# Loose groups of three tiles in a graph kernel, and attribute gathers beside the sorting

## The edit

Loose tiles go in groups of 3 instead of 4: 149 groups, 5 of them in the head (15 tiles instead of 64) and 12 in each iteration (36 tiles instead of 32), placed ahead of six of the eight legs. The head converts two steps of the table per group. Gathered rows and their indices have six buffers (18 tiles instead of 16); attributes and selections keep four, of 3 tiles (12 instead of 16). The last quarter of a sheaf's scatter matmuls (`strike`) is done one sheaf later. Ranking and ordering become one block, sheaf by sheaf, and GpSimd gathers the attributes of the first 24 of 48 units (8 tiles each) in it, 2 more in the block after it, and the other 22 in `_arrange`.

```diff
-LOOSE = -(-(EDGE_TILES - SHEAVES * LOT + NODE_TILES - 1) // GROUP)
-LBLOCKS = -(-LOOSE * GROUP // P)
+BUNCH = 3
+DRAWS = 6
+DEEP = 4
+LOOSE = -(-(EDGE_TILES - SHEAVES * LOT + NODE_TILES - 1) // BUNCH)
+LBLOCKS = -(-LOOSE * BUNCH // P)
 LCOLS = LBLOCKS * P
-HALF = 4
-BODY = 2 * HALF
-LEAD = LOOSE - SHEAVES * HALF
+PLACES = (0, 1, 3, 4, 5, 7)
+PER = len(PLACES)
+BODY = 2 * PER
+LEAD = LOOSE - SHEAVES * PER
 QUEUE = SHEAVES * LOT
...
+UNIT = 8
+SHELVES = 4
+AHEAD = 24
+BESIDE = 2
 TURN = 5
+assert 2 * LEAD == (NODE_TILES + 1) // TURN
...
+            def order(i):
+                e.wait_ge(c.scattered.sem, c.scattered.at(i + 1))
+                e.wait_ge(c.drawn.sem, c.drawn.at(i - 3))
+                for a in range(LOT):
+                    last = e.matmul(ordered_ps[:, i % 4, 0:3 * LOT], hots[i % 2][:, a, :],
+                                    loads[i % 2][:, a, :, :].rearrange("p v x -> p (v x)"),
+                                    start=a == 0, stop=a == LOT - 1)
+                last.then_inc(c.lined.sem, 1)
...
                 last.then_inc(c.spent.sem, 1)
+                if i > 0:
+                    order(i - 1)
+            order(SHEAVES - 1)
...
+                sums, x = upto_s[i % 2], score
+                e.wait_ge(c.spent.sem, c.spent.at(i + 1))
+                e.wait_ge(c.chunked.sem, c.chunked.at(i - 1))
+                step(lambda: e.tensor_tensor_scan(sums[:, 0:half], ones, ps[:, 2, 0:half], 0.0, ALU.mult, ALU.add))
+                e.tensor_tensor_scan(sums[:, half:cells], ones, ps[:, 3, 0:half], sums[:, half - 1:half],
+                                     ALU.mult, ALU.add).then_inc(c.summed.sem, 1)
+                e.wait_ge(c.summed.sem, c.summed.at(i + 1))
+                e.tensor_tensor(x.rearrange("p (k x) -> p k x", k=2), ps[:, 0:2, 0:half],
+                                sums.rearrange("p (k x) -> p k x", k=2), ALU.add).then_inc(c.added.sem, 1)
                 if i + 1 < SHEAVES:
                     belong(i + 1)
-                sums, got, x = upto_s[i % 2], ps[:, i % 2, :, :], score[i % 2]
-                e.wait_ge(c.spent.sem, c.spent.at(i + 1))
-                e.wait_ge(c.chunked.sem, c.chunked.at(i - 1))
-                step(lambda: e.tensor_tensor_scan(sums[:, 0:half], ones, got[:, 2, 0:half], 0.0, ALU.mult, ALU.add))
-                e.tensor_tensor_scan(sums[:, half:cells], ones, got[:, 3, 0:half], sums[:, half - 1:half],
-                                     ALU.mult, ALU.add).then_inc(c.summed.sem, 1)
-                e.wait_ge(c.summed.sem, c.summed.at(i + 1))
-                step(lambda: e.tensor_tensor(x.rearrange("p (k x) -> p k x", k=2), got[:, 0:2, 0:half],
-                                             sums.rearrange("p (k x) -> p k x", k=2), ALU.add))
+                e.wait_ge(c.added.sem, c.added.at(i + 1))
                 step(lambda: e.tensor_tensor(x, x, member[i % 2], ALU.mult))
-                e.tensor_reduce(lots(rank, i), x.rearrange("p (s a) -> p a s", a=LOT), AX.X, ALU.add
-                                ).then_inc(c.added.sem, 1)
-            e.wait_ge(c.added.sem, c.added.at(SHEAVES))
-            step(lambda: e.tensor_copy(whole_q, rank))
-            step(lambda: e.tensor_scalar(whole_q, whole_q, 7, None, ALU.arith_shift_right))
-            step(lambda: e.tensor_copy(high, whole_q))
-            step(lambda: e.scalar_tensor_tensor(low, high, -float(P), rank, ALU.mult, ALU.add))
-    for g in (c.hot, c.spent, c.chunked, c.summed, c.added):
+                step(lambda: e.tensor_reduce(lots(rank, i), x.rearrange("p (s a) -> p a s", a=LOT), AX.X, ALU.add))
+                step(lambda: e.tensor_copy(lots(whole_q, i), lots(rank, i)))
+                step(lambda: e.tensor_scalar(lots(whole_q, i), lots(whole_q, i), 7, None, ALU.arith_shift_right))
+                step(lambda: e.tensor_copy(lots(high, i), lots(whole_q, i)))
+                step(lambda: e.scalar_tensor_tensor(lots(low, i), lots(high, i), -float(P), lots(rank, i),
+                                                    ALU.mult, ALU.add))
+                e.wait_ge(c.lined.sem, c.lined.at(i - 1))
+                step(lambda: e.tensor_tensor(tile_hot, wide(lots(high, i), LOT, LOT), deep(number[:, 0:LOT], LOT, LOT),
+                                             ALU.is_equal))
+                for v, values_v in enumerate(values):
+                    e.tensor_tensor(loads[i % 2][:, :, v, :], tile_hot, wide(lots(values_v, i), LOT, LOT), ALU.mult
+                                    ).then_inc(c.keyed.sem, 1)
+                e.wait_ge(c.keyed.sem, c.keyed.at(3 * i + 3))
+                e.tensor_tensor(hots[i % 2], wide(lots(low, i), LOT, P), deep(c.iota[:, :], LOT, P), ALU.is_equal
+                                ).then_inc(c.scattered.sem, 1)
+                if i >= 2:
+                    name(i - 2)
+            for i in range(SHEAVES - 2, SHEAVES):
+                name(i)
+
+        @block_.gpsimd
+        def _(e):
+            for unit in range(AHEAD):
+                if unit % 2 == 0:
+                    e.wait_ge(c.close.sem, c.close.at(unit // 2 + 1))
+                _fetch(c, e, unit, unit, shelves)
+
+        @block_.sync
+        def _(e):
+            _stow(c, e, 0, AHEAD, shelves)
...
+            for k in range(BESIDE):
+                _fetch(c, e, AHEAD + k, k, shelves)
...
+def _fetch(c, e, unit, k, shelves):
+
+    b = k % SHELVES
+    if k >= SHELVES:
+        e.wait_ge(c.stowed[b].sem, c.stowed[b].at(16 * (k // SHELVES)))
+    for a in range(UNIT):
+        at = unit * UNIT + a
+        e.indirect_dma_start(shelves[b][:, a, :], None, c.attr,
+                             bass.IndirectOffsetOnAxis(ap=c.edgeS[:, at:at + 1], axis=0)).then_inc(c.fetched[b].sem, 16)
+
+
+def _stow(c, e, first, count, shelves):
+
+    per = LOT // UNIT
+    for k in range(count):
+        b, unit = k % SHELVES, first + k
+        e.wait_ge(c.fetched[b].sem, c.fetched[b].at(16 * UNIT * (k // SHELVES + 1)))
+        e.dma_start(c.sorted_attr[unit // per, :, unit % per * UNIT:(unit % per + 1) * UNIT, :], shelves[b]
+                    ).then_inc(c.stowed[b].sem, 16)
+    for b in range(min(SHELVES, count)):
+        e.wait_ge(c.stowed[b].sem, c.stowed[b].at(16 * len(range(b, count, SHELVES))))
...
+def _arrange(c, first, shelves):
+
+    count = QUEUE // UNIT - first
...
+                _fetch(c, e, first + k, k, shelves)
...
-    flat = c.gbuf.rearrange("p a b x -> p (a b x)")
-    r.gbuf = flat[:, 0:RING * GROUP * width].rearrange("p (a b x) -> p a b x", a=RING, b=GROUP)
-    ring = c.ebuf.rearrange("p a b x -> p (a b x)")
-    r.near = [ring[:, k * 512:(k + 1) * 512].bitcast(I16) for k in range(2)]
+    tile, at = BUNCH * P, DRAWS * BUNCH * P
+    r.gbuf = c.rings[:, 0:DRAWS * BUNCH * width].rearrange("p (a b x) -> p a b x", a=DRAWS, b=BUNCH)
+    r.ebuf = c.rings[:, at:at + DEEP * tile].rearrange("p (a b x) -> p a b x", a=DEEP, b=BUNCH)
+    r.sel = c.rings[:, at + DEEP * tile:at + 2 * DEEP * tile].rearrange("p (a b x) -> p a b x", a=DEEP, b=BUNCH)
...
     def legs_of(i, h, m):
-        if m == HALF - 1:
-            return [(*later(i, h), k) for k in range(2)] if exists(*later(i, h)) else []
-        return [(i, h, 2 * m + 2 + k) for k in range(2)]
+        here = {0: (3,), 1: (4,), 2: (5, 6), 3: (7,)}.get(m)
+        if here is not None:
+            return [(i, h, k) for k in here]
+        return [(*later(i, h), k) for k in ((0,) if m == 4 else (1, 2))] if exists(*later(i, h)) else []
...
-                if real(i, n):
-                    index(i, n)
-                    select(i, n)
+                if real(i, n + DRAWS - 1):
+                    index(i, n + DRAWS - 1)
+                if real(i, n + DEEP - 1):
+                    select(i, n + DEEP - 1)
...
-                for m in range(HALF):
-                    scatter(i, h * HALF + m)
-                    gather(i, h, m)
-                    if m and exists(*earlier(i, h)):
-                        strike(*earlier(i, h), m - 1)
-                if exists(*earlier(i, h)):
-                    strike(*earlier(i, h), batches - 1)
+                for k in range(LEGS):
+                    if k in PLACES:
+                        scatter(i, h * PER + PLACES.index(k))
+                    if k % 2 == 0:
+                        hop = hops_of(i, h, k // 2)
+                    leg(i, h, k, hop[k % 2 * LEG:(k % 2 + 1) * LEG])
+                    if k == 1 and exists(*older(i, h)):
+                        strike(*older(i, h), batches - 1)
+                    if k in (3, 5, 7) and exists(*earlier(i, h)):
+                        strike(*earlier(i, h), (k - 3) // 2)
...
-                prior = earlier(i, h)
-                for m in range(HALF):
-                    n = h * HALF + m
+                for m in range(PER):
+                    n = h * PER + m
                     if edge and real(i, n + 2):
                         join(i, n + 2)
-                    if fresh and not initial(i, h, m):
```

(165 more changed lines are left out.)

121 lines of the change are left out of this document (62 added, 59 removed).

## What the kernel has to compute

```python
h = jax.nn.relu(gcn_conv(x, W1, b1)); L0 = gcn_conv(h, W2, b2)      # norm[e] * h[src], summed by dst
aggregated = jax.ops.segment_sum(x[src], dst, num_segments=625)     # L1
for l in range(5):                                                  # L2
    m = jax.nn.relu(h[src] + edge_attr)
    agg = jax.ops.segment_sum(m, dst, num_segments=n)
    z = h + agg
    z = jax.nn.relu(_bn(z @ W1[l] + b1[l], bn1_g[l], bn1_b[l])) @ W2[l] + b2[l]
    z = _bn(z, bn_g[l], bn_b[l])
    ...
    h = z + h
# L3: two attention convolutions over the same edges
```

## Baseline

| | us |
|---|---|
| median of 3 runs | 9735.48 |
| lowest to highest | 9730.08 to 9742.45 |
| the profiled execution | 9730.9 |
| its span | 9729.0 |

### One profiled run, no edit

One profiled execution on the slowest core, in us unless ns is written; L12 is line 12 of the kernel. 1 busy time (PEld: TensorE's weight loads), 2 busy tenths in 40 slices (PEclk: granted clock), 3 DMA queues, 4 the chain that ended last, 5 costly groups with the idle time before them and its releaser, 6 DMA issues. The chain is left out here.

```text
span 9729.0 us, 248016 instructions
## 1 busy us (share of the span) xinstructions
PE 6675.1 (69%) x61765; PEld 5735.6 (59%) x61771; DVE 5549.5 (57%) x14642; ACT 4712.9 (48%) x12464; POOL 5775.6 (59%) x5865
## 2 busy tenths in 40 slices
PE   4367758869910499599599699689856666556664
PEld 1265546659810388488488488488545555445554
DVE  6746655545510366566566566556636666656667
ACT  3023334344310455555555555555457766466674
POOL 0026667757657765466466366366277776477773
PEclk8558979969955699799799799799868888778887
DMA  1016644435423577477377477477356665466673
GB/s 38 4 34 184 189 110 131 125 111 144 115 87 108 160 227 208 126 228 222 114 225 227 110 223 230 108 224 227 92 168 195 196 190 158 117 177 192 190 204 98
DMA packets 1219139, 1512.22 MB, mean 155 GB/s; under 512 B 206349, under 2 KB 806577, under 8 KB 1199462
## 3 DMA queue, kind: packets, MB, share of 16 engines
q1 hardware_dynamic: 1010758, 1056.08, 34.7%
q0 software_dynamic: 207968, 451.45, 18.6%
HBM read 1277.16 MB, written 229.67 MB: 155 GB/s over the span
## 5 line engine op out<-in xcount | busy, mean ns | idle before, releaser
L1923 POOL DMA_INDIRECT rings<-rows_key,idx x2688 | 2616.0, 973 | 1668.4 <-ACT idx L1936 839.4
L1193 POOL DMA_INDIRECT bigDEF<-rows_key_value,idx x1664 | 1647.3, 990 | 690.0 <-issue 658.2
L2050 PE MATMUL wide<-bigDEF,bigC 128*128 128x128 bf16 (+2 forms) x32256 | 1713.7, 214 | 304.1 <-DMA bigC<-sheaf_hots 186.6
L2050 PEld LDWEIGHTS wide<-bigDEF,bigC 128*128 128x128 bf16 x32256 | 1639.2, 99 | 376.5 <-issue 330.0
L2015 PE MATMUL part<-rings 128*128 128x128 f32 (+1 forms) x7168 | 1095.3, 302 | 1081.8 <-ACT rings L1951 718.7
L2015 PEld LDWEIGHTS part<-rings 128*128 128x128 f32 (+1 forms) x7168 | 1002.8, 198 | 1179.6 <-issue 1044.3
L2158 DVE TENSOR_TENSOR bigDEF<-bigDEF,part 128x128 f32 (+1 forms) x3584 | 1018.3, 284 | 769.1 <-PE part L2015 248.1
L1936 ACT COPY idx<-pairs 128x4 int32 (+1 forms) x896 | 168.3, 190 | 2491.6 <-PE part L2015 1933.4
L1943 ACT ACTIVATE rings<-iota,pairs 128x128 f32<-128x128 f32 x3584 | 1143.9, 390 | 3.4
L1923 POOL DMA_INDIRECT rings<-rows_hidden,idx x896 | 863.4, 964 | 413.4 <-issue 250.9
L1309 PE MATMUL part<-bigB,rings 128*128 x3328 | 670.8, 363 | 371.0 <-ACT rings L1220 246.7
(11 more groups left out here) (424 smaller groups left out, 10072.6 us busy)
## 6 DMA issues: line engine op xcount, KB each, us to landing
bigC<-sheaf_hots SPq DMA_DIRECT2D x1152, 256.0 KB
rings<-in_attr SPq DMA_DIRECT2D x2240, 64.0 KB
bigC<-sheaf_attr SPq DMA_DIRECT2D x120, 1024.0 KB
walk_value<-bigDEF SPq DMA_DIRECT2D x416, 256.0 KB
rings<-walk_value SPq DMA_DIRECT2D x416, 256.0 KB
rings<-sheaf_steps SPq DMA_DIRECT2D x192, 256.0 KB
sheaf_hots<-bigC SPq DMA_DIRECT2D x192, 256.0 KB
bigB<-sheaf_hots SPq DMA_DIRECT2D x192, 256.0 KB
```

What stands on the lines that cost most here:

```text
L1193: e.indirect_dma_start(gbuf[:, g, r, :], None, table, bass.IndirectOffsetOnAxis(ap=c.idx[:, g, r:r + 1], axis=0)).then_inc(c.gathered[g].s ...
L1923: e.indirect_dma_start(gbuf[:, n % RING, r, 0:width], None, table, bass.IndirectOffsetOnAxis(ap=c.idx[:, n % RING, r:r + 1], axis=0)).then ...
L2050: last = e.matmul(to, hot, terms, start=x < LOT and x % batch == 0 and j == 2, stop=x >= MARCH - LOT, skip_group_check=True)
```

## Expected

Bounds: GpSimd's lone attribute gathers, the sorting (VectorE, then TensorE), and passes with gather-paced heads and TensorE-bound bodies. Savings of 265 + 240 + 40 + 50 = 595 us gave 9140 us, 8 in 10 between 9050 and 9330.

## Timing with the edit

The kernel now needs 5.8% less time.

The kernel took 9170.84 us (median of 4 runs, 9164.14 to 9176.64), against 9732.78 us before (4 runs): a ratio of 0.9422, 95% interval 0.9410 to 0.9434. That is 562 us less, where 595 us were forecast; 9140 us was the likeliest time and 9050 to 9330 us the range.

The account below looks back on a forecast made before the run.

Parts of the forecast that it names:

- the attribute layers: Five passes with edge attributes: each loses about 48 us through a shorter head and slightly longer body, 240 us in all.
- Attribute gathers beside the sorting: Attribute gathers' own stage, 490 us for 384: 208 move beside the sorting, 176 stay at about 225 us, 265 us go.
- The sorting is even: Sorting before the gathers: one VectorE stage of about 270 us for 287; 192 gathers need 245 us, starting 35 us late.
- The head: Opening of an attribute layer's pass: 15 loose tiles for 64, same table conversion, about 38 us for 100.
- The tiles moved into the body cost TensorE 13 us: Attribute layer's body, taken as TensorE's (514 of 560 us busy): 48 moved tiles at 0.27 us each add 13 us.
- The first L0 pass gains 50 us: First L0 pass, TensorE at 413 of 540 us and held by its other loads: 50 us less.
- The L1 pass and the second L0 pass: L1, shaped like an attribute layer with gathers as floor, gains 40 us; second L0, already bound by gathers, gains nothing.
- The other side: Body groups of three: 0.6 us more for each of 1152 costs 690 us, giving 9830 us; slower had chance 0.04.

## Looking back

### Why the prediction was right, and where it was not

**The time.** 9140 us was forecast with 9050 to 9330 us, and 9171 us came. That the total came so close is partly luck, as two errors cancelled: the attribute layers gained 82 us more than forecast, and the first L0 pass came out 112 us worse. The main cause is twofold. First, 208 attribute gathers moved from a stage in which only GpSimd worked to the sorting, where GpSimd was free: the new sorting alone, put into the kernel before, took 9465.3 us for 9739.8, which is 275 us. Second, 49 loose tiles of each pass moved from a head where GpSimd sets the pace to a body where a tile costs little. With a long head put back (87 tiles for 15) the kernel took 9624.8 us against 9724.6 for the kernel before, and there a tile costs 1.16 us in the head and 0.26 us in the body. By these slopes the 49 tiles are worth 49 x 0.90 = 44 us of the 64 us by which an attribute layer became shorter; the other 20 us are taken up below.

**Attribute gathers beside the sorting: right, 265 us forecast, 260 measured.** In a stage where every other engine is at 0.00 us, each gather moved elsewhere is worth its whole period, which is 1.25 us here (478 us for 384 gathers); the 1.28 us of the prediction came from a window 12 us wider than the stage. That stage went from 478 to 218 us between its first and last gather, with 208 of 384 gathers gone. With all of them put back there the kernel took 9405.3 us instead of 9170.8.

**"The sorting is even": nearly, by a misread stage.** The prediction took the sorting as 287 us, but the trace before has ordering operations of VectorE until 589 us, and the next block starts at 601: it is 325 us, and the ends of the windows had been laid too early. Afterwards it is 309 us. It could be shorter still: for its last 33 us VectorE has nothing left to do, while GpSimd is still gathering. They show as VectorE's idle time in front of the next block (the releaser that the row names is the end of the block, which all engines reach together), and without gathers in the sorting the first L0 pass starts 39 us earlier:

```profile
550.71 0.18 DVE L893 CAST W<-rings 128x16 int32<-128x16 f32 x1 [7.22 <-ACT rings L871]
583.60 0.17 DVE L994 MEMSET bigC<- 128x128 f32 x1 [32.70 <-PEq L844]
```

The prediction gave GpSimd 245 us for 192 gathers there, 1.28 us each; it took 1.38 us each. So "even" held because the new stage starts from 325 us and not from 287. In all the first L0 pass starts 11 us earlier.

**The head: right in mechanism and close in size.** An attribute layer's head (first gather to first leg) was forecast to fall from 100 to 38 us and fell from 99.6 to 42.4 us. A head tile costs nearly a whole gather period, a body tile does not: 72 tiles put back cost 1.16 us each in the head, and the body lost 0.26 us for each.

**"The tiles moved into the body cost TensorE 13 us": the price fits and the term still failed.** The slope measured with the long head, 0.26 us a tile with five buffers against six, lies beside the 0.27 of the prediction. But the body did not grow from 558.5 to 571 us; it fell to 551.2. The step took the old body as TensorE's, full, where it still held waits. These are 400 us of the first layer's body, as a window (busy us per engine, clock, DMA share, GB/s) and as the largest wait of TensorE's matmuls (us in total, times, longest), before and then after:

```profile
3400.00:3800.00 400.00, 372.23 (x4413) 354.63 (x4411) 254.29 (x711) 225.31 (x558) 265.53 (x276) 1.00 0.74 228
PE wide L2050 <- DMA bigC<-sheaf_hots: 27.8, 18, 2.1
```

```profile
3100.00:3500.00 400.00, 389.92 (x4553) 367.85 (x4551) 273.14 (x790) 263.64 (x701) 304.61 (x314) 1.00 0.80 241
PE wide L2117 <- DVE bigC L2201: 9.2, 14, 1.0
```

TensorE waited 28 us for the one-hots' load and afterwards 9 us in all for the drain (VectorE's step that takes the legs' results out of PSUM); its busy time in such a stretch went from 372 to 390 of 400 us. The body came out 20 us below the 571. With four buffers for gathered rows instead of six, 12 tiles deep for 18, it is 563 us, so up to 12 us of the 20 go with depth; how much of that lies between the old 16 tiles and 18 was not measured. The other 8 us came with something else in the change: the order of loads and legs and of the scatter's last quarter changed with it, and was not taken apart. Together with a head 4 us longer than forecast this makes 64 us a layer instead of 48.

**"The first L0 pass gains 50 us": wrong, it lost 62.** Its head fell from 85 to 25 us between first loose matmul and first leg. Its body of legs grew from 592 to 715 us. The 50 us had no sum behind them: the prediction read the pass as held by "its other loads" and never asked what the new order does to them. The body as a window, before and then after:

```profile
740.00:1325.00 585.00, 446.11 (x5979) 338.58 (x5978) 365.29 (x1216) 198.61 (x546) 355.27 (x374) 0.91 0.67 188
```

```profile
662.00:1377.00 715.00, 501.00 (x6187) 375.95 (x6188) 377.51 (x1284) 247.49 (x696) 404.23 (x425) 0.85 0.57 158
```

TensorE is busy some 50 us longer, where 49 tiles would make 13 us at the 0.26 us of an attribute layer, the clock is lower (0.85 for 0.91), and TensorE is idle for 214 us instead of 139. In this pass VectorE makes each leg's one-hots from a list of steps that a DMA brings into one of two buffers. The change makes the next sheaf's second and third legs in one go, just ahead of the drain; the third needs a list whose load could start only when its buffer came free. The timeline shows one sheaf's end (start, duration, engine, line; in brackets the idle time before it and what ended it; SPq is the DMA queue of SyncE, and the rows of ScalarE, GpSimd and the weight loads are left out):

```profile
984.46 0.62 DVE L2182 TENSOR_SCALAR bigC<-rings,node 128x512 bf16<-128x512 int16 x2 [0.17 <-issue]
985.31 0.34 SPq L1930 DMA_DIRECT2D sheaf_hots<-bigC  x1
985.92 0.34 SPq L1925 DMA_DIRECT2D rings<-sheaf_steps  x1
988.70 0.62 DVE L2182 TENSOR_SCALAR bigC<-rings,node 128x512 bf16<-128x512 int16 x2 [3.62 <-DMA rings<-sheaf_steps]
989.23 1.41 DVE L2203 COPY bigC<-wide 128x256 f32<-128x256 f32 x4
...
990.44 1.46 PE L2117 MATMUL wide<-bigDEF,bigC 128*128 x24 [6.99 <-DVE bigC L2203]
```

VectorE stands 3.62 us on the list, the drain (L2203) is behind it, and TensorE stands 6.99 us on the drain. VectorE waited for these lists before the change too. From 800 to 1200 us its waits, and then TensorE's largest, were these before:

```profile
DVE bigC L2112 <- DMA rings<-sheaf_steps: 87.4, 84, 1.9
PE lump L2073 <- DVE bigC L2119: 64.8, 21, 4.9
```

and after:

```profile
DVE bigC L2182 <- DMA rings<-sheaf_steps: 95.4, 26, 4.2
PE wide L2117 <- DVE bigC L2203: 83.8, 13, 7.0
```

The sum of VectorE's waits is nearly the same; after, they come in fewer and longer pieces, one of them ahead of every drain. With the third leg's one-hot alone moved behind the drain, the pass fell from 739 to 707 us between its first and last loose matmul and the kernel from 9170.8 to 9137.3 us, which shows this order as 32 of the 63 us by which the pass is longer than before. It is not more because part of the wait came back: from 800 to 1200 us TensorE's wait for the drain fell from 84 to 38 us, and the one for the sums of the loose tiles rose from 5 to 56 us. Moving the one-hots ahead of the sums too brought the pass to 695 us, 676 being the pass before. That leaves 19 us open against the pass before, and more against the forecast: the body is then still 671 us for 592, and the 49 tiles explain about 13 of these 79 us. TensorE's largest wait is there the one for the loose tiles' sums (80 us in 400), and what sets it was not found.

**The L1 pass and the second L0 pass: right.** 40 us less (40 forecast), and 4 us more (none forecast). The second L0 pass is bound by gathers before and after (1.27 us each from first to last), so moving tiles inside it does not help.

**The other side.** Groups of three did not cost 0.6 us each in hand-overs: an attribute layer's body with 36 tiles in twelve groups to an iteration took 551 us, one with 32 in eight 558 us.

### What to carry to other kernels

Price a piece of work by who is idle where it stands: the same loose tile cost 1.16 us in the head, where GpSimd's gathers set the pace, and about 0.26 us in the body. Before calling a stretch one engine's, subtract its busy time and name the waits that fill the rest, for a change of order and of depth can take those too. And when a change moves where an engine makes its next inputs, check each place where it now waits for a load ahead of something another engine is waiting for; one such place left TensorE idle for 7 us at a sheaf's end here. Do not book such a wait at its full length, though: taking this one away brought 32 us over 24 sheaves, 1.3 us each, as part of it came back as a wait for VectorE's next work.

### What the runs showed of the hardware

**GpSimd pays for VectorE's company, and VectorE hardly for GpSimd's.** An indirect gather of a tile of attributes, GpSimd alone and then beside the sorting (count, busy us and mean ns of one, idle before them):

```profile
L1057 POOL DMA_INDIRECT bigC<-in_attr,W x176 | 166.1, 944 | 112.8 <-PEq L1084 59.4 <-issue 53.3
```

```profile
L1057 POOL DMA_INDIRECT bigC<-in_attr,W x180 | 194.7, 1082 | 103.7 <-issue 54.6 <-DVE W L893 49.1
```

944 ns became 1082 ns on average, with single ones up to 2349 ns, and the period went from 1.25 to 1.38 us. Of the 192 gathers issued while VectorE ranks and orders 42 took over 1 us, and every one of them overlapped one of two operations that read two tensors from SBUF, a TENSOR_TENSOR of 2.3 us (L922) or one of 0.97 us (L908). VectorE's busy time was the same to 0.04 us in 257. The one operation that became longer is L922, without gathers and then with them:

```profile
L922 DVE TENSOR_TENSOR bigB<-rings,iota 128x2048 f32<-128x2048 f32 x21 | 48.1, 2292 | 0.7
```

```profile
L922 DVE TENSOR_TENSOR bigB<-rings,iota 128x2048 f32<-128x2048 f32 x20 | 46.7, 2336 | 0.7
```

From its first to its last start, over 24 sheaves, that is 253.3 us and 254.6 us. The Trainium skill says in "GPSIMD Engine Reference", section "Key points", that GpSimd shares its SBUF interfaces with VectorE and contends with VectorE's instructions that have two SBUF inputs. More than half of VectorE's busy time in the sorting is in such operations, and the trace agrees, by the 42 gathers above. Others of the kind, such as L919 of 0.42 us, stood beside none of the 42.

**A wait of 7 us costs TensorE more than itself.** Windows of the first L0 pass after, around the sheaf's end shown above (the column behind the busy times is the granted clock):

```profile
984.00:990.00 6.00, 0.00 (x0) 0.00 (x0) 2.20 (x8) 1.45 (x4) 2.89 (x3) 0.57 0.64 197
990.00:995.00 5.00, 4.56 (x55) 4.04 (x56) 4.08 (x15) 1.38 (x5) 0.45 (x1) 0.50 0.28 105
995.00:1000.00 5.00, 4.97 (x66) 3.46 (x65) 2.91 (x10) 1.72 (x6) 2.91 (x4) 0.99 0.76 182
```

TensorE does nothing for 6 us, the clock falls to 0.50 (1.2 GHz), and the next 24 leg matmuls take 1.46 us, where the same pass has 24 of them in 0.87 us at full clock. Over the body of this pass the clock is 0.85, for 0.91 before. The Trainium skill describes this in "TensorE: Matmul & The Clock Gate", section "HAM oscillation — how this bites in real kernels": a loop whose short bursts of matmuls are divided by waits lets the clock fall again and again. The trace agrees: from 800 to 1200 us the granted clock falls to 0.50 at least once in every sheaf. It does so before the change too, but for shorter.
